# Seven column chunks become six, with the edge tiles in nine segments: a GNN layer on one core

## The chip, the cores and the metric

One Trainium2 chip (trn2), one of its cores. The metric is the device time of one execution in microseconds. The engines are named as the profile names them: PE (TensorE, with PEld for its weight loads), DVE (VectorE), ACT (ScalarE), POOL (GpSimd) and SP (SyncE, which here only issues DMAs).

## What is computed

6250 nodes with 128 features, 200,000 edges; the destinations `dst` are sorted and crowd at small numbers (a uniform variable squared), the sources `src` are random.

```python
h = jnp.maximum(_layernorm(x, axis=-1), 0.0)
# inside the layer:
H = _gelu(X @ W1.T + b1)
X_src = H[src]
W_tar = _gelu(X_src @ WA.T) @ WB.T                       # [edges, 4]
cross = X_src[:, :, None] * W_tar[:, None, :]            # [edges, 128, 4]
agg = _gelu(jax.ops.segment_sum(cross, dst, num_segments=num_nodes))
out_edge = jnp.einsum('ehm,em->eh', agg[dst], W_tar)
cnt = jax.ops.segment_sum(ones, dst, num_segments=num_nodes)
agg_node = jax.ops.segment_sum(out_edge, dst, num_segments=num_nodes)
agg_node = agg_node / jnp.maximum(cnt, 1.0)[:, None]
feat = _gelu(jnp.concatenate([agg_node, H], axis=1))
out = x + (feat @ W2.T + b2)
```

The heavy part is the sum over edges: for each destination, the sum of its sources' products H x W_tar (4 x 128 numbers), of W_tar, and the number of edges.

## The kernel before

**Prologue.** For 13 groups of up to four node tiles (128 nodes each) the kernel makes H, W_tar and the products, and stores them twice in HBM: as rows of `node_table` for the gathers, and as `product_parts`, 49 blocks of 128 sources, each product split into three bf16 parts (388 KB a block). Between these steps DVE computes keys for the edge tiles (`chunk_keys`, one call for each chunk in loop passes 6 to 12).

**Two ways to sum.** The edges stand in tiles of 128, in order of destination.

- *Gathered part*, destinations from D0 = 1792: POOL gathers the 128 source rows of a tile from `node_table` into a ring of 18 (L590). Two tiles are a gather group: DVE makes `eq` (L951) and `mask` (L960), PE sums the group into PSUM (L1244, L1247), DVE adds the result to an accumulator in SBUF (L972). 367 groups. An f32 matmul of L1244 stands as two records in the trace.
- *Dense part*, destinations below D0, cut into column chunks at `EDGE`: 100 columns, five times 298, and 202. For a chunk the kernel first counts how many edges lead from each of the 49 x 128 sources to each column: for every edge tile DVE makes a one-hot of source block and column (`hots`, L992), ACT a one-hot of the source inside its block (L713, L718), and PE multiplies the two (L1266). One to six tiles (`GSZ`) are accumulated in PSUM as a count group, which DVE then adds to the count table (`add_counts`, L984) at a column read from `base_c`; the table's window for a group is `CWS` = 8 or 10 columns wide. Then PE multiplies every source block with its slice of the table: a *unit* is 12 matmuls of the chunk's full width (3 parts x 4 mixes, L1281) and two of half of it (L1285). A chunk has 49 units, and SP loads one block of `product_parts` for each into a ring of four (L466).

**Stages and slots.** `schedule()` writes the order by hand. Stage 0 has 30 slots without units, which count the last chunk. Stages 1 to 7 have 49 slots, one unit each, and take the chunks from the last (202 columns) down to the first (100 columns); stage s runs the units of one chunk and counts the tiles of the next, spread over slots 2 to 45. The gather groups are dealt to the stages by `GATHERS` = 30, 55, 55, 55, 55, 54, 52, 11. In every slot PE and DVE take the gather groups first, then the count groups, and PE then its unit; each engine runs in that order, with semaphores between them. DVE's ring of one-hots has `HA` = 6 tiles, ACT's two batches of four (`HB`), PSUM two banks for count groups, and `make_eq` may run three groups ahead of PE.

**Stage ends.** ACT evacuates four PSUM banks (L724, L726), SP stores the chunk's columns, DVE takes the largest of its sums (L1045). In the last stage DVE also reduces the whole count table of chunk 0 to its largest entry (L1049) at slot 0, ahead of that slot's gather groups, and at slot 24 checks that every group fits its window (`check_bounds`, L1001 to L1036); if one does not, a general path runs at the end. After the last stage come the weights of each node, and 13 output pieces.

Of the kernel before, what the change touches and what calls it, by code (L numbers as in the profile page):

```python
# [8 lines left out]
D = 128  # L9
MIX = 4  # L10
# [21 lines left out]
CW = max(CWS)  # L32
BW = max(WIDE) + CW
GROUPS = [(TO[k] - FROM[k]) // GSZ[k] for k in range(K)]
ORDER = list(range(K - 1, -1, -1))
TILE0 = {k: sum(TO[j] - FROM[j] for j in ORDER[:ORDER.index(k)]) for k in ORDER}
GROUP0 = {k: sum(GROUPS[j] for j in ORDER[:ORDER.index(k)]) for k in ORDER}
CTT = sum(TO[k] - FROM[k] for k in range(K))
CGG = sum(GROUPS)
EXACT = 256  # L40
# [4 lines left out]
G0 = 830  # L45
# [24 lines left out]
GATHERS = [30, 55, 55, 55, 55, 54, 52, 11]  # L70
# [41 lines left out]
def gnn_kernel(nc, x, src_e, dst_e, dst_g, w1t, b1, wat, wbt, w2t, b2, out):  # L112
# [10 lines left out]
    with ctx:  # L123
# [28 lines left out]
        dn = at(HALF, MIX * D0).rearrange("p (m n) -> p m n", m=MIX)  # L152
# [82 lines left out]
        S0 = max(TO[k] - FROM[k] for k in range(K))  # L235
# [9 lines left out]
        assert 2 * CGG <= MIX * max(WIDE) and NG <= CGG and CWS[K - 2:] == [CWS[K - 1]] * 2  # L245
# [15 lines left out]
        x_own = at(0, NT * D).rearrange("p (a d) -> p a d", d=D)  # L261
# [362 lines left out]
        def _(act):  # L624
# [105 lines left out]
            for i, slot in enumerate(SLOTS):  # L730
                for k, j in slot.counts:
                    for t in range(GSZ[k]):
                        first_slot.setdefault((TILE0[k] + GSZ[k] * j + t) // HB, i)
            made = 0
            for i, slot in enumerate(SLOTS):
                s = slot.stage
                k = K - s
                if s >= 2 and slot.at == 0:
# [6 lines left out]
                    if b >= 2:  # L745
                        clear(b % 2, NT - AB, NT)
# [54 lines left out]
        def _(v):  # L801
# [77 lines left out]
            for c in range(NCH + 5):  # L879
# [11 lines left out]
                if 6 <= c < 6 + K:  # L891
                    chunk_keys(ORDER[c - 6])
                if c == 6 + K:
# [81 lines left out]
            def add_counts(k, j):  # L975
                cg = GROUP0[k] + j
                v.wait_ge(counted, TILE0[k] + GSZ[k] * (j + 1))
                if j == 0:
                    v.wait_ge(counts_clear[k % 2], count_wait(k))
                if cg > 0:  # L980
                    v.wait_ge(counts_added, cg)
                w = CWS[k]
                to = counts[k % 2][:, :, bass.ds(starts_c.pop(cg), w)]
                nc.vector.tensor_tensor(to, to, ps[:, 1 + cg % 2, 0:NT * w].rearrange("p (a w) -> p a w", w=w),  # L984
                                        ALU.add).then_inc(counts_added, 1)

            def hots(k, j):
                for t in range(GSZ[k]):
                    ct = TILE0[k] + GSZ[k] * j + t
# [374 lines left out]
```

## Time and profile before

| | |
|---|---|
| median of 3 runs | 1483.17 us (1481.41 to 1487.4) |
| the profiled execution | 1484.14 us, span 1482.4 us |
| PE busy | 1166.7 us (79% of the span), 8452 matmuls |
| DVE busy | 996.0 us (67%), 2905 instructions |
| ACT busy | 644.5 us (43%) |
| POOL busy | 845.9 us (57%) |
| DMA moved | 238.41 MB, mean 161 GB/s |

How to read it: a stage begins with the first L1281 of its chunk. By that, stage 0 runs from 218 to 309 us of the span, stages 1 to 7 from there to 1405.6, and the tail takes 76.8 us. PE's busy time counts matmuls by their modelled ends, which overlap, so a price is better taken from the starts of neighbouring instructions where nothing waits.

### The profile page before, as it was taken

What the parts mean: (1) busy time and instruction counts of PE and PEld (TensorE: products, weight loads), DVE (VectorE), ACT (ScalarE), POOL (GpSimd) and SP (SyncE); (2) the same over time, 40 slices, a digit from 0 to 9 for tenths busy, and PEclk for the clock granted to TensorE, in tenths of its full rate; (3) what the DMA queues carried; (4) which work ended last, traced back from release to release, by engine and by line L of the source; (5) the groups of instructions that cost most, each with busy time, mean ns of one, the idle gap of its engine ahead of it and who ended that gap; (6) DMA issues with size and microseconds to landing.
All of it is one profiled execution on the core that took longest, in us unless ns stands there. A gap on an engine that the chain in (4) does not pass through costs nothing.

```text
span 1482.4 us, 27769 instructions
## 1 busy us (share of the span) xinstructions
PE 1166.7 (79%) x8452; PEld 825.1 (56%) x8452; DVE 996.0 (67%) x2905; ACT 644.5 (43%) x1415; POOL 845.9 (57%) x845
## 2 busy tenths in 40 slices
PE   4655207787878898889897998989999899986638
PEld 2434204456656666666665666656666676655614
DVE  8979457766775566556665777758888577754047
ACT  5655343423333333234441554537766567620025
POOL 4756566665666666666666566655555556540026
PEclk9766555578999999999999999999999999987759
DMA  5243442245555555565565665565555656578742
GB/s 198 108 164 159 177 176 49 49 125 151 157 175 159 177 177 157 167 189 160 155 175 156 172 174 158 164 175 160 154 155 163 174 161 174 160 185 275 271 117 80
DMA packets 98626, 238.41 MB, mean 161 GB/s; under 512 B 22644, under 2 KB 36291, under 8 KB 96533
## 3 DMA queue, kind: packets, MB, share of 16 engines
q1 hardware_dynamic: 74990, 183.96, 39.5%
q0 software_dynamic: 23488, 52.66, 14.3%
q8 instruction: 71, 1.16, 0.3%
q14 instruction: 77, 0.63, 0.1%
HBM read 203.19 MB, written 33.36 MB: 160 GB/s over the span
## 4 chain that ended last, share of the span: by engine, by line
PE 59%; DVE 10%; issue 10%; DMA 8%; POOL 4%; another core or an unknown queue 4%; ACT 2%; DVEq 2%; SPq 0%; ACTq 0%; POOLq 0%
PE ps L1281 25%; PE ps L1266 16%; PE ps L1244 11%; DMA q<-product_parts 3%; DMA product_parts<-big 3%; PE ps L1247 3%; POOL big L578 2%; PE ps L1285 2%; DVE big L984 2%; DVE q L992 1%; DVE big L915 1%; DVE big L972 1%; ACT big L686 1%; DVE mask L960 1%
## 5 line engine op out<-in xcount | busy, mean ns | idle before, releaser
L590 POOL DMA_INDIRECT q<-node_table,src_g x734 | 702.1, 957 | 451.2 <-PE ps L1247 201.8
L1281 PE MATMUL ps<-big,q 128*128 128x298 bf16 (+2 forms) x4116 | 571.0, 282 | 47.9 <-DMA q<-product_parts 29.4
L1281 PEld LDWEIGHTS ps<-big,q 128*128 128x128 bf16 x4116 | 366.1, 102 | 140.1 <-DMA q<-product_parts 33.4
L984 DVE TENSOR_TENSOR big<-big,ps 128x490 f32 (+1 forms) x434 | 276.3, 637 | 194.4 <-PE ps L1266 133.3
L718 ACT ACTIVATE hot_b<-off_b,ones 128x512 bf16<-128x512 bf16 x231 | 166.5, 721 | 508.9 <-PE ps L1266 402.9
L992 DVE TENSOR_SCALAR q<-iota_a,q 128x490 bf16<-128x490 f16 (+1 forms) x922 | 293.8, 363 | 45.5 <-PE ps L1266 16.1
L1244 PE MATMUL ps<-mask,q 128*128 128x96 f32 x1468 | 250.3, 296 | 94.0 <-DVE mask L960 59.1
L1266 PE MATMUL ps<-q,hot_b 128*128 128x490 bf16 (+1 forms) x922 | 264.6, 381 | 53.5 <-issue 31.1
L713 ACT ACTIVATE off_b<-iota_b,q 128x128 bf16<-128x128 bf16 x922 | 294.0, 389 | 6.2
L1244 PEld LDWEIGHTS ps<-mask,q 128*128 128x128 f32 x1468 | 215.7, 208 | 137.0 <-DVE mask L960 71.1
L972 DVE TENSOR_TENSOR big<-big,ps 128x120 f32 x367 | 101.4, 276 | 110.8 <-PE ps L1247 55.5
L1285 PE MATMUL ps<-big,q 128*128 128x149 bf16 (+2 forms) x686 | 154.8, 227 | 0.0
L1266 PEld LDWEIGHTS ps<-q,hot_b 128*128 128x128 bf16 x922 | 73.3, 97 | 138.6 <-issue 51.0
L960 DVE TENSOR_TENSOR mask<-eq,q 128x192 f32<-128x192 bf16 x367 | 129.5, 353 | 1.5 <-issue 0.9
L1285 PEld LDWEIGHTS ps<-big,q 128*128 128x128 bf16 x686 | 69.6, 102 | 35.3 <-issue 2.1
L951 DVE TENSOR_TENSOR eq<-iota,dloc_g 128x48 bf16<-128x48 f32 x367 | 73.6, 201 | 22.5 <-PE ps L1247 14.8
L578 POOL TENSOR_TENSOR big<-big 128x2048 f32<-128x2048 f32 (+1 forms) x13 | 62.4, 4796 | 37.8 <-DVE big L915 37.8
L1247 PE MATMUL ps<-eq,q 128*13 128x24 bf16 x734 | 75.7, 177 | 0.7 <-issue 0.7
L1247 PEld LDWEIGHTS ps<-eq,q 128*13 128x13 bf16 x734 | 35.9, 88 | 39.3 <-issue 9.0
L679 ACT ACTIVATE big<-big 128x2048 bf16<-128x2048 f32 (+1 forms) x13 | 23.6, 1812 | 78.5 <-DMA product_parts<-big 48.4
L915 DVE TENSOR_TENSOR big<-big 128x2048 bf16<-128x2048 f32 (+1 forms) x13 | 28.2, 2168 | 39.4 <-ACT big L686 39.4
L1222 PE MATMUL ps<-wb_sb,big 128*128 128x4 f32 x98 | 18.5, 311 | 44.8 <-DVE big L903 44.8
(125 smaller groups left out, 694.9 us busy)
## 6 DMA issues: line engine op xcount, KB each, us to landing
q<-product_parts SPq DMA_DIRECT2D x343, 388.0 KB
product_parts<-big SPq DMA_DIRECT2D x12, 1552.0 KB, 5.7
q<-node_table,src_g POOLq DMA_INDIRECT x734
node_table<-big SPq DMA_DIRECT2D x12, 280.0 KB, 2.8
own_part<-big SPq DMA_DIRECT2D x12, 256.0 KB, 2.8
big<-own_part SPq DMA_DIRECT2D x3, 1024.0 KB, 8.8
dense_columns<-q SPq DMA_DIRECT2D x5, 596.0 KB
big<-dense_columns SPq DMA_DIRECT2D x5, 596.0 KB, 5.7
```

What stands on the lines that cost most here:

```text
L590: pool.indirect_dma_start(out=ring[:, t % R, :], out_offset=None, in_=table, in_offset=bass.IndirectOffsetOnAxis(ap=src_g[:, t:t + 1], axi ...
L713: last = nc.scalar.activation(off_b[:, i, :], iota_b[:, :], ACT.Abs, bias=nkey_b[:, t:t + 1])
L718: nc.scalar.activation(hot_b[:, b % 2, 0:n, :], off_b[:, 0:n, :], ACT.Relu, bias=ones[:, :], scale=-1.0).then_inc(hot_b_ready, 1)
L960: nc.vector.tensor_tensor(mask[:, g % MB, :, :, :], eq[:, g % MB, :, None, :].to_broadcast([P, G, MIX, W]), ring[:, s:s + G, D:D + MIX][:, ...
L972: nc.vector.tensor_tensor(to, to, group_psum(g, 0, SLOT) .rearrange("p (m w) -> p m w", w=W), ALU.add).then_inc(added, 1)
L984: nc.vector.tensor_tensor(to, to, ps[:, 1 + cg % 2, 0:NT * w].rearrange("p (a w) -> p a w", w=w), ALU.add).then_inc(counts_added, 1)
L992: nc.vector.tensor_scalar(hot_a[:, ct % HA, 0:NT * CWS[k]], iota_a[:, 0:NT * CWS[k]], key_a[:, ct:ct + 1], None, ALU.is_equal).then_inc(ho ...
L1244: nc.tensor.matmul(o[:, 0:MIX * W], ring[:, s + t, 0:D], mask[:, b, t, :, :], start=(t == 0), stop=(t == G - 1))
L1247: last = nc.tensor.matmul(o[0:NP, MIX * W:SLOT], ring_b[:, s + t, TP:TP + NP], eq[:, b, t, :], start=(t == 0), stop=(t == G - 1))
L1266: nc.tensor.matmul(ps[:, 1 + cg % 2, 0:NT * CWS[k]], hot_b[:, ct // HB % 2, ct % HB, :], hot_a[:, ct % HA, 0:NT * CWS[k]], start=(t == 0), ...
L1281: last = nc.tensor.matmul(ps[:, 3 + m, 0:n], c[:, LEAD + P * (MIX * part + m):LEAD + P * (MIX * part + m + 1)], counts[k % 2][:, a, 0:n], ...
L1285: nc.tensor.matmul(ps[:, 3 + m, n:n + n // 2], c[:, 0:P], counts[k % 2][:, a, n // 2 * m:n // 2 * (m + 1)], start=False, stop=False)
```

## The change

The dense part now ends at destination 1664 instead of 1792 (13 node tiles instead of 14) and has six chunks: 164 columns, which come first, and five times 300. So there are six dense stages after stage 0, and the last one has 300 columns. The 128 destinations between go to the gathered part, which grows from 367 to 382 groups. `GATHERS` deals them as 32, 60, 60, 60, 66, 70, 34.

The edge tiles of a chunk are cut into segments, each with its own group size and window, where before a chunk had one size. The totals fall from 922 tiles in 434 groups to 883 in 393. Counted beside the stages 0 to 5 there are now 54, 94, 106, 122, 156 and 351 tiles in 54, 74, 53, 61, 67 and 84 groups; before, beside the stages 0 to 6, 61, 91, 100, 116, 140, 210 and 204 tiles in 61, 91, 50, 58, 70, 70 and 34 groups. `chunk_keys` is called nine times, in loop passes 6 to 14. `buf(k)` names the count buffer so that the first chunk counted still uses buffer 0; the last chunk's is now buffer 1, and the dense results go to buffer 0.

```diff
-EDGE = [0, 100, 398, 696, 994, 1292, 1590, 1792]
+EDGE = [0, 300, 600, 900, 1200, 1500, 1664]
-FROM = [0, 191, 388, 514, 617, 704, 782]
-TO = [204, 401, 528, 630, 717, 795, 843]
-GSZ = [6, 3, 2, 2, 2, 1, 1]
-CWS = [10, 10, 10, 10, 10, 8, 8]
+class Seg:
+    def __init__(self, k, lo, hi, g, cw):
+        self.k, self.lo, self.hi, self.g, self.cw = k, lo, hi, g, cw
+        self.n, self.ng = hi - lo, (hi - lo) // g
...
+SEGS = [Seg(5, 759, 813, 1, 8),
+        Seg(4, 718, 772, 1, 8), Seg(4, 678, 718, 2, 10),
+        Seg(3, 586, 692, 2, 10),
+        Seg(2, 478, 600, 2, 10),
+        Seg(1, 402, 492, 2, 10), Seg(1, 336, 402, 3, 10),
+        Seg(0, 198, 351, 3, 10), Seg(0, 0, 198, 6, 10)]
...
+def buf(k):
+    return (K - 1 - k) % 2
...
+GROUPS = {k: [Group(seg, j) for seg in SEGS if seg.k == k for j in range(seg.ng)] for k in range(K)}
...
-G0 = 830
+G0 = 800
...
-GATHERS = [30, 55, 55, 55, 55, 54, 52, 11]
+GATHERS = [32, 60, 60, 60, 66, 70, 34]
...
-            counts = [(k, j) for j in share(GROUPS[k], q - first, last - first)] if k >= 0 else []
+            counts = [GROUPS[k][j] for j in share(len(GROUPS[k]), q - first, last - first)] if k >= 0 else []
...
-                if 6 <= c < 6 + K:
-                    chunk_keys(ORDER[c - 6])
-                if c == 6 + K:
+                if 6 <= c < 6 + len(SEGS):
+                    chunk_keys(SEGS[c - 6])
+                if c == 6 + len(SEGS):
                     chained()
                     nc.vector.memset(done[:, :], 0.0).then_inc(keys_ready, 1)
...
-            def hots(k, j):
-                for t in range(GSZ[k]):
-                    ct = TILE0[k] + GSZ[k] * j + t
+            def hots(group):
+                for ct in group.tiles:
                     if ct >= HA:
                         v.wait_ge(counted, ct - HA + 1)
...
                 if s == K and slot.at == 0:
                     v.wait_ge(counts_added, CGG)
-                    nc.vector.tensor_reduce(most_p[:, :], counts[0][:, :, 0:WIDE[0]], axis=AX.XY, op=ALU.max)\
+                    nc.vector.tensor_reduce(most_p[:, :], counts[buf(0)][:, :, 0:WIDE[0]], axis=AX.XY, op=ALU.max)\
                         .then_inc(most_ready, 1)
```

The lines of the changed kernel that answer to those before: L951 is L979, L960 is L988, L972 is L1000, L984 is L1011, L992 is L1018, L1045 is L1071, L1049 is L1075, L1244 is L1270, L1247 is L1273, L1266 is L1291, L1281 is L1306, L1285 is L1310.

Three places show what the tables do to the order. First DVE, in the stage that counts chunk 0, where its first destinations are counted in groups of six tiles. Before, one slot and the start of the next (a TENSOR_LOAD fetches a column into a register):

```order
L945 TENSOR_LOAD base_g
L951 TENSOR_TENSOR eq<-iota,dloc_g 128x48
L960 TENSOR_TENSOR mask<-eq,q 128x192
L945 TENSOR_LOAD base_c
L992 TENSOR_SCALAR q<-iota_a,q 128x490 x6
L984 ISA
L984 TENSOR_TENSOR big<-big,ps 128x49x10
L945 TENSOR_LOAD base_g
L951 TENSOR_TENSOR eq<-iota,dloc_g 128x48
```

One group of six one-hots and one addition stand between two gather groups. In the changed kernel, at the same destinations:

```order
L973 TENSOR_LOAD base_c
L1018 TENSOR_SCALAR q<-iota_a,q 128x490 x6
L1011 ISA
L1011 TENSOR_TENSOR big<-big,ps 128x49x10
L973 TENSOR_LOAD base_c
L1018 TENSOR_SCALAR q<-iota_a,q 128x490 x6
L1011 ISA
L1011 TENSOR_TENSOR big<-big,ps 128x49x10
L973 TENSOR_LOAD base_g
L979 TENSOR_TENSOR eq<-iota,dloc_g 128x48
L988 TENSOR_TENSOR mask<-eq,q 128x192
```

Two groups, twelve one-hots and two additions, now stand there. PE in the same slots, up to the first matmuls of the unit, before:

```order
L1244 MATMUL ps<-mask,q 128x96 x2
L1247 MATMUL ps<-eq,q 13x24 x2
L1266 MATMUL ps<-q,hot_b 128x490 x6
L1281 MATMUL ps<-big,q 128x298
L1285 MATMUL ps<-big,q 128x149
```

And after:

```order
L1270 MATMUL ps<-mask,q 128x96 x2
L1273 MATMUL ps<-eq,q 13x24 x2
L1270 MATMUL ps<-mask,q 128x96 x2
L1273 MATMUL ps<-eq,q 13x24 x2
L1291 MATMUL ps<-q,hot_b 128x490 x12
L1306 MATMUL ps<-big,q 128x300
L1310 MATMUL ps<-big,q 128x150
```

The slot carries twelve count tiles instead of six, and two or three slots in seven a second gather group, as this one does. Last, DVE at the turn into the last stage of the changed kernel:

```order
L1000 ISA
L1000 TENSOR_TENSOR big<-big,ps 128x5x24
L1075 TENSOR_REDUCE most_p<-big 128x1
L1071 TENSOR_REDUCE smax<-sstage 1x1
L973 TENSOR_LOAD base_g
L979 TENSOR_TENSOR eq<-iota,dloc_g 128x48
L988 TENSOR_TENSOR mask<-eq,q 128x192
```

The place of the reduction is the same as before, ahead of the first masks of the stage; what it reads has grown from 49 x 100 to 49 x 300 entries.

## Rows read from the trace of the kernel before

**Rows 1.** Stages 0 to 7: busy (count) of PE, PEld, DVE, ACT, POOL; PEclk, DMA share, GB/s.

```profile
218.00:309.00 91.00, 66.23 (x247) 37.05 (x247) 69.55 (x218) 35.27 (x81) 57.56 (x60) 0.50 0.21 48
309.00:473.90 164.90, 132.11 (x1109) 104.22 (x1107) 110.45 (x345) 46.68 (x110) 101.06 (x107) 0.92 0.57 161
473.90:641.50 167.60, 146.58 (x1117) 104.54 (x1117) 98.92 (x316) 57.67 (x139) 106.91 (x112) 1.00 0.56 170
641.50:813.40 171.90, 149.65 (x1132) 107.48 (x1133) 107.38 (x341) 65.90 (x159) 107.30 (x113) 0.97 0.58 165
813.40:977.90 164.50, 154.81 (x1156) 108.35 (x1156) 122.14 (x375) 77.88 (x189) 101.58 (x108) 0.99 0.61 170
977.90:1154.30 176.40, 166.43 (x1221) 114.06 (x1222) 137.99 (x443) 113.96 (x279) 103.60 (x109) 0.99 0.58 158
1154.30:1320.20 165.90, 160.56 (x1197) 112.50 (x1198) 119.83 (x394) 103.74 (x261) 99.46 (x105) 0.99 0.61 168
1320.20:1405.60 85.40, 55.09 (x752) 49.14 (x752) 23.21 (x96) 0.92 (x5) 6.18 (x7) 0.74 0.88 272
```

**Rows 2.** PE's timeline at the end of stage 6: start, us, instruction, count.

```profile
1308.65 1.42 PE L1266 MATMUL ps<-q,hot_b 128*128 128x490 bf16 x6
1309.91 0.29 PE L1281 MATMUL ps<-big,q 128*128 128x298 bf16 x1
...
1311.56 0.58 PE L1244 MATMUL ps<-mask,q 128*128 128x96 f32 x4
...
1312.21 0.30 PE L1281 MATMUL ps<-big,q 128*128 128x298 bf16 x1
```

**Rows 3.** PE's timeline in stage 1: one unit of 202 columns.

```profile
406.28 0.25 PE L1281 MATMUL ps<-big,q 128*128 128x202 bf16 x1
...
407.41 0.61 PE L1244 MATMUL ps<-mask,q 128*128 128x96 f32 x4
```

**Rows 4.** The end of stage 3, two stretches; columns as in rows 1.

```profile
804.80:811.20 6.40, 2.37 (x22) 1.85 (x20) 0.56 (x2) 0.00 (x0) 4.74 (x6) 1.00 0.45 120
811.20:818.00 6.80, 4.59 (x22) 3.24 (x23) 3.17 (x13) 5.26 (x15) 1.88 (x2) 0.50 0.40 96
```

**Rows 5.** DVE's timeline in stage 6.

```profile
1230.71 0.65 DVE L984 TENSOR_TENSOR big<-big,ps 128x490 f32 x1
1231.29 0.20 DVE L951 TENSOR_TENSOR eq<-iota,dloc_g 128x48 bf16<-128x48 f32 x1
...
1237.30 1.73 DVE L992 TENSOR_SCALAR q<-iota_a,q 128x490 bf16<-128x490 f16 x6
```

**Rows 6.** DVE's timeline at the turn from stage 6 to 7.

```profile
1310.80 0.20 DVE L951 TENSOR_TENSOR eq<-iota,dloc_g 128x48 bf16<-128x48 f32 x1
...
1312.67 0.21 DVE L951 TENSOR_TENSOR eq<-iota,dloc_g 128x48 bf16<-128x48 f32 x1
...
1315.42 5.25 DVE L1049 TENSOR_REDUCE most_p<-big 128x1 f32<-128x4900 bf16 x1
```

**Rows 7.** ACT's timeline in stage 6: two batches of one-hots.

```profile
1231.16 0.72 ACT L718 ACTIVATE hot_b<-off_b,ones 128x512 bf16<-128x512 bf16 x1
...
1233.22 0.72 ACT L718 ACTIVATE hot_b<-off_b,ones 128x512 bf16<-128x512 bf16 x1
```

**Rows 8.** POOL's timeline in stage 2: a gather that nothing held.

```profile
553.20 0.94 POOL L590 DMA_INDIRECT q<-node_table,src_g  x1 [0.30 <-issue]
```

**Rows 9.** Waits of the whole span: us in total, times, longest.

```profile
POOL q L590 <- PE ps L1247: 201.8, 167, 13.3
```

**Rows 10.** DVE's timeline in stage 7: the bounds check, first instruction and the one behind.

```profile
1342.23 2.83 DVE L1001 TENSOR_REDUCE q<-q 1x34 f32<-1x204 int32 x14
...
1355.37 0.18 DVE L951 TENSOR_TENSOR eq<-iota,dloc_g 128x48 bf16<-128x48 f32 x1
```

**Rows 11.** DVE's timeline in the prologue, loop passes 12 and 13.

```profile
140.95 3.19 DVE L850 TENSOR_SCALAR q<-q 128x34 f32<-128x34 f32 x1
...
160.60 2.29 DVE L915 TENSOR_TENSOR big<-big 128x2048 bf16<-128x2048 f32 x1 [7.45 <-ACT big L686]
```

More of the change, by code:

```diff
@@ L234, in gnn_kernel @@
         assert 3 * ET <= KEY0
-        S0 = max(TO[k] - FROM[k] for k in range(K))
+        S0 = max(seg.n for seg in SEGS)
         scr = [q[:, STAGE0 + S0 * i:STAGE0 + S0 * (i + 1)] for i in range(3)]
@@ L730, in _ @@
             for i, slot in enumerate(SLOTS):
-                for k, j in slot.counts:
-                    for t in range(GSZ[k]):
-                        first_slot.setdefault((TILE0[k] + GSZ[k] * j + t) // HB, i)
+                for group in slot.counts:
+                    for ct in group.tiles:
+                        first_slot.setdefault(ct // HB, i)
             made = 0
@@ L1059, in _ @@
                         add_group(pending_g.pop(0))
-                for k, j in slot.counts:
-                    cg = GROUP0[k] + j
-                    starts_c[cg] = column(regs_c[cg % 4], base_c[:, cg:cg + 1], WIDE[k])
-                    hots(k, j)
+                for group in slot.counts:
+                    cg = group.number
+                    starts_c[cg] = column(regs_c[cg % 4], base_c[:, cg:cg + 1], WIDE[group.k])
+                    hots(group)
                     if pending_c:
-                        add_counts(*pending_c)
-                    pending_c = (k, j)
+                        add_counts(pending_c)
+                    pending_c = group
                 if not slot.counts and pending_c:
-                    add_counts(*pending_c)
+                    add_counts(pending_c)
                     pending_c = None
@@ L1257, in _ @@
                     sum_group(group_psum(g, 0, SLOT), g % MB, G * g % R)
[L1258 to L1259 removed]
+                for group in slot.counts:
+                    cg, n = group.number, NT * group.cw
                     if cg >= 2:
                         pe.wait_ge(counts_added, cg - 1)
[L1262 to L1263 removed]
+                    for ct in group.tiles:
                         pe.wait_ge(hot_a_ready, ct + 1)
                         pe.wait_ge(hot_b_ready, ct // HB + 1)
[L1266 to L1268 removed]
+                        nc.tensor.matmul(ps[:, 1 + cg % 2, 0:n], hot_b[:, ct // HB % 2, ct % HB, :],
+                                         hot_a[:, ct % HA, 0:n], start=(ct == group.tiles[0]),
+                                         stop=(ct == group.tiles[-1])).then_inc(counted, 1)
                 if s >= 1:
@@ L1281, in _ @@
                             last = nc.tensor.matmul(ps[:, 3 + m, 0:n], c[:, LEAD + P * (MIX * part + m):LEAD + P * (MIX * part + m + 1)],
-                                                    counts[k % 2][:, a, 0:n], start=(a == 0 and part == 0),
+                                                    counts[buf(k)][:, a, 0:n], start=(a == 0 and part == 0),
                                                     stop=(a == NT - 1 and part == SPL - 1))
```

107 lines of the change are left out of this document (54 added, 53 removed).

## The prediction

> **What bounds the kernel now.** I read the table by stage first [rows 1]. A stage is one dense chunk: 49 slots, each with one unit of dense matmuls, the gather groups dealt to it, and counts for the next chunk. The reader should see that stages 2 to 6 (298 columns) take 164.5 to 176.4 us with PE busy 87 to 97%, at full clock, and that stage 7, the 100-column chunk, still takes 85.4 us with PE busy 55.1: there DMA moves 272 GB/s at a busy share of 0.88, because every chunk reads all 49 `product_parts` blocks whatever its width. Next come PE's prices, from starts in a stretch without waits [rows 2]: a 298-column unit 1311.56 - 1309.91 = 1.65 us, a gather group 1312.21 - 1311.56 = 0.65, a count tile (1309.91 - 1308.65) / 6 = 0.21. For the 202-column chunk a unit is 407.41 - 406.28 = 1.13 [rows 3]; on the line through the two, 164 columns cost 0.92 and 300 cost 1.66.
>
> Summed, PE needs in stage 2 49 x 1.65 + 55 x 0.65 + 100 x 0.21 = 137.7; in stages 3 to 6, with 116, 140, 210, 204 tiles and 55, 55, 54, 52 groups, 141.0, 146.0, 160.1, 157.5. Against the measured stages that leaves 29.9, 30.9, 18.5, 16.3 and 8.4 us of small stops, fewer as the stage fills. One of those in stage 3 is a stop of PE for 6.4 us, after which the clock stood at half for 6.8 us [rows 4].
>
> VectorE's prices [rows 5, 6]: a one-hot tile 1.73 / 6 = 0.29, a count addition 1231.29 - 1230.71 = 0.58, a gather group (1312.67 - 1310.80) / 2 = 0.93 (two eq, two masks, two additions between those starts). ScalarE makes four one-hots in 1233.22 - 1231.16 = 2.06, 0.515 each [rows 7]. Pool issues a gather every 0.94 + 0.30 = 1.24 when nothing holds it [rows 8], and it is often held: it waited 201.8 us in 167 places for PE to free ring slots [rows 9]. So PE, with VectorE close behind, bounds stages 2 to 6.
>
> **The change, stage by stage.** Seven dense stages become six; the eight stretches of [rows 1] sum to 1187.6 us, and I give each its new time.
>
> Stage 0 (91.0 before, half clock): 54 one-tile groups for 61, 32 gather groups for 30. At VectorE's prices -7 x 0.87 + 2 x 0.93 = -4.2; PE overlaps part, so 88.
>
> Stage 1 (164.9): neither engine is full (PE 132.1, VectorE 110.5), they wait on each other. Count groups fall from 91 to 74, 20 of them with a second tile: on VectorE -17 x 0.87 + 20 x 0.29 + 5 x 0.93 = -4.3. The unit falls by 0.21, 10.3 on PE. I take 157. From below Pool bounds it, 120 gathers x 1.24 = 149; from above a clock that stays at half longer, 180.
>
> Stages 2 to 4: sums 49 x 1.66 + 60 x 0.65 + 106 x 0.21 = 142.6, with 122 tiles 146.0, and with 66 groups and 156 tiles 157.0. Carrying stops of 28, 27 and 18 us gives 171, 173 and 175 (before 167.6, 171.9, 164.5). Pool's floor in stage 4, 132 x 1.24 = 164, is just covered.
>
> Stage 5 now counts all of chunk 0: 351 tiles in 84 groups beside 70 gather groups, and this is the term that matters. Slots 2 to 45 get 84 / 44 = 1.91 groups, in all slots 1.43 gather groups. In the first 26.7 slots (groups of three, 5.73 tiles) PE needs 1.66 + 0.93 + 1.20 = 3.79, VectorE 1.33 + 1.11 + 1.66 = 4.10. In the next 17.3 (groups of six, 11.5 tiles) PE needs 5.0, VectorE 1.33 + 1.11 + 3.32 = 5.76, ScalarE 11.45 x 0.515 = 5.90. So the bound passes from PE to VectorE and ScalarE. With 0.15 to 0.2 for handing over: 26.7 x 4.25 + 17.3 x 6.1 + 5 x 2.59 + 3 for the start = 235. From below PE alone, 81.3 + 45.5 + 73.7 = 200.5, say 205; from above VectorE waits each time for PE to take the six tiles that its ring holds, half a microsecond a slot more, 260.
>
> Stage 6, chunk 0 at 300 columns, replaces stage 6 and stage 7 (251.3 together): 49 x 1.66 + 34 x 0.65 = 103.4, and 4.5 for the turn between the chunks and small stops. It also uncovers two pieces of VectorE work that lay beside the DMA-bound stage. L1049 took 5.25 us for 4,900 elements [rows 6]; over 14,700 it takes 15.75. It began at 1315.42, 4.8 us ahead of the stage; so it ends 11 us into it, and PE's second slot now has a gather group whose mask is queued behind it: about 10 us of waiting. The bounds check held VectorE from 1342.23 to 1355.37 [rows 10]; with nine segments about 14, of which the two gather groups by which VectorE leads PE (some 6 us here) cover less than half: 8 more. Each such stop may cost PE half clock for 6.8 us as in [rows 4], 5 us together. 131, from 108 (both covered) to 150. DMA has one chunk's 49 blocks to load, about what stage 7 moved in 85.4 us, and 46 more gathers; it fits below.
>
> Ahead of the stages two more key calls fall on VectorE, at a place where it idled 7.45 us; the longest instruction of such a call took 3.19 [rows 11]. Taken at +1 (0 to 5). The tail has its thirteen output pieces as before, with a wider last evacuation: +1 (0 to 3).
>
> Sum: 88 + 157 + 171 + 173 + 175 + 235 + 131 = 1130, which is 57.6 below 1187.6. With +2 that is -55.6 on the profiled execution's 1484.1 (its span 1482.4 and 1.7 around it): 1428.5. The median of the runs is 1483.2, 1 us lower, within their spread. I predict 1429.
>
> One rule speaks against stage 5. In the trace, gathers do not lengthen when VectorE makes more one-hots: Pool's 112 gathers of stage 2 took 106.91 us (0.955 each) beside 100 tiles, the 105 of stage 6 99.46 (0.947) beside 204 [rows 1]. The Trainium skill ("SBUF — State Buffer", Who interferes with whom) says that a VectorE instruction of this kind (`tensor_scalar` in a two-port mode) and GpSimd exclude each other for the whole instruction. The trace does not agree to any size that matters here.
>
> **Rivals.** (1) *Gathers set the pace; slower.* Stages 1 to 4 all hold 55 gather groups and all take 164.5 to 171.9, though PE's need differs by 40 us. If a group costs 3.04 us (167.6 / 55), stages 1 to 3 take 182 each, stage 4 201, stage 5 stays at 235: 88 + 3 x 182 + 201 + 235 + 131 = 1201, and 1484.1 + 13.4 + 2 = 1500. Against it: Pool waits for PE, not PE for gathers [rows 9]. It decides if stage 2 passes 178. (2) *Stages 5 and 6 lighter.* VectorE and ScalarE run well ahead, both uncovered pieces are hidden: 205 and 110, so 1429 - 30 - 21 = 1378. For it: in stage 6 VectorE at 120 of 166 us was no hindrance. (3) *Heavier hand-overs.* 260 and 155: 1429 + 25 + 24 = 1478, no measurable change. (4) *One-hots block Pool.* Each gather waits out the one-hots: stage 5 140 x 1.24 + 351 x 0.29 = 275, stage 4 209, stages 2 and 3 180 and 184: 1429 + 40 + 34 + 9 + 11 = 1523. By the same sum stage 6 before would be 104 x 1.24 + 204 x 0.29 = 188, and it was 165.9; so almost excluded. By the skill's rule just named this is what would happen. (5) *The check at the end finds a group wider than its window* and the general path runs: some multiple of the time. On the reference's inputs no group spans more than 5 columns of 8 or 8 of 10, so 0.01.
>
> **How the numbers follow.** Forecast 0.70 (1395 to 1475), (1) 0.08, (2) 0.12, (3) 0.07, (4) 0.02, (5) 0.01. The likeliest stands: 1429. The range takes in the forecast and (2), 1378 to 1475. What a measurement of this kernel tells from no change is about 0.5%, 7 us, so faster means below 1476: 0.70 + 0.12 and a little of (3), 0.84; (3) for the rest, same 0.05; (1), (4), (5), slower 0.11.
>
> **What would show it.** Seven dense starts become six; stage 2 at 171, not 180. Stage 5 near 235 with VectorE busy about 220, and PE waiting there for one-hots of VectorE and ScalarE; near 205 means PE still bounds it, 260 that the hand-overs cost. In stage 6 a reduction of 15.75 us, then about 10 us of PE waiting for a mask, and again 8 us at the bounds check. The forecast fails most easily in stage 5, where every engine is within 20% of the bound, and in stage 1, where no engine is.

## The result: slower by 2.3%

The changed kernel takes 1518.38 us (median of 8 runs, 1515.14 to 1522.31), the kernel before, timed beside it, 1484.01 (8 runs, 1481.41 to 1487.8). The ratio is 1.023, 95% interval 1.0213 to 1.0248. The forecast was 1429 us, in a range of 1378 to 1475. The profiled execution has a span of 1515.0 us, 32.6 above the 1482.4 of before.

### The profile after, by stage

The first view is the table of engine busy times over seven stretches, one for each stage, from stage 0 on, then the tail. It answers to [rows 1]; the columns are the stretch, its length, the busy time and count of PE, PEld, DVE, ACT and POOL, the granted clock, the DMA share and GB/s.

```profile
216.60:311.10 94.50, 64.50 (x253) 39.03 (x254) 65.38 (x206) 31.30 (x71) 60.74 (x64) 0.50 0.21 49
311.10:487.90 176.80, 137.65 (x1142) 107.79 (x1141) 108.10 (x345) 48.67 (x116) 111.26 (x117) 0.85 0.53 155
487.90:673.75 185.85, 156.69 (x1152) 110.31 (x1153) 105.88 (x340) 61.58 (x149) 117.92 (x124) 0.96 0.54 157
673.75:852.70 178.95, 161.32 (x1168) 112.79 (x1169) 116.24 (x364) 67.95 (x164) 110.64 (x117) 0.95 0.56 158
852.70:1053.06 200.36, 174.31 (x1239) 117.37 (x1239) 131.72 (x422) 85.97 (x209) 126.62 (x133) 0.97 0.52 150
1053.06:1308.26 255.20, 216.37 (x1451) 138.22 (x1452) 202.22 (x645) 178.11 (x447) 135.03 (x142) 0.98 0.44 120
1308.26:1436.30 128.04, 111.86 (x890) 85.97 (x890) 49.93 (x172) 0.94 (x5) 50.92 (x53) 0.91 0.72 201
1436.30:1515.00 78.70, 42.24 (x176) 21.25 (x176) 41.96 (x49) 31.82 (x41) 35.34 (x18) 0.75 0.30 93
```

Set against the forecast:

| stage | before | forecast | rival (1) | after |
|---|---|---|---|---|
| 0 | 91.0 | 88 | 88 | 94.5 |
| 1 | 164.9 | 157 | 182 | 176.8 |
| 2 | 167.6 | 171 | 182 | 185.9 |
| 3 | 171.9 | 173 | 182 | 179.0 |
| 4 | 164.5 | 175 | 201 | 200.4 |
| 5 | 176.4 | 235 | 235 | 255.2 |
| 6 (6 and 7 before) | 251.3 | 131 | 131 | 128.0 |

The saved stage came out as forecast: 123 us went there. But stages 1 to 4 gained nothing and together cost 742.0 us instead of 668.9 before, 73 more, and stage 5 took 79 more. With +3.5 in stage 0, -1.4 ahead of it and +1.9 in the tail that is the 32.6. Against the forecast, stages 1 to 4 are 66 us too long and stage 5 is 20. Rival (1), gathers set the pace, had a chance of 0.08 and gave stages 1 to 4 nearly as they are.

The second view is the list of costliest groups: busy time, mean ns of one, idle time of the engine just before them and what ended most of it.

```profile
L619 POOL DMA_INDIRECT q<-node_table,src_g x764 | 731.6, 958 | 491.8 <-PE ps L1273 206.2
L1011 DVE TENSOR_TENSOR big<-big,ps 128x490 f32 (+1 forms) x393 | 251.7, 640 | 215.0 <-PE ps L1291 138.1
...
L1270 PE MATMUL ps<-mask,q 128*128 128x96 f32 x1528 | 269.6, 303 | 138.2 <-DVE mask L988 87.7
...
L988 DVE TENSOR_TENSOR mask<-eq,q 128x192 f32<-128x192 bf16 x382 | 134.8, 353 | 1.3 <-DVE eq L979 0.7
```

VectorE waits 215.0 us ahead of the count additions (L1011), mostly for PE; PE waits for VectorE's masks; Pool waits 206.2 us for PE, as in [rows 9]. And no mask waits for a gather to land: 1.3 us in all. On this page the gathers look hidden, as the forecast read them. The next view shows where they are not.

### A signal that comes late

Part of the timeline of the kernel after, stage 4: start, duration, engine, line, and in brackets the idle time ahead and who ended it; "remote" is a release that the trace can't place.

```profile
952.16 0.20 PE L1273 MATMUL ps<-eq,q 128*13 128x24 bf16 x2
...
952.29 0.59 PE L1291 MATMUL ps<-q,hot_b 128*128 128x490 bf16 x2
...
952.80 1.01 POOL L619 DMA_INDIRECT q<-node_table,src_g  x1 [0.30 <-issue]
...
953.10 0.59 PE L1291 MATMUL ps<-q,hot_b 128*128 128x490 bf16 x2 [0.22 <-issue]
...
955.38 0.72 ACT L747 ACTIVATE hot_b<-off_b,ones 128x512 bf16<-128x512 bf16 x1 [2.33 <-remote]
955.41 0.67 DVE L1011 TENSOR_TENSOR big<-big,ps 128x490 f32 x1 [2.16 <-remote]
955.49 0.94 POOL L619 DMA_INDIRECT q<-node_table,src_g  x1 [1.67 <-remote]
```

In the code all three wait, besides earlier work of their own engine, for PE alone: L747 and L1011 for counted tiles, L619 for a summed gather group. The count pair that L1011 adds ends at 952.88, the gather group that frees Pool's ring slots at 952.36. Yet all three engines go on together at 955.4, 2.5 us and more after the matmuls. I paired every count addition that waited over 0.2 us with the last matmul of its group: in stages 2, 3 and 4 the median from the matmul's end to the release is 2.21, 2.11 and 1.52 us (26, 30 and 27 waits). In the kernel before it is 2.31, 2.10 and 0.51, and the list of waits of its stage 2 had said so:

```profile
L984 DVE TENSOR_TENSOR big<-big,ps 128x490 f32 x50 | 33.6, 672 | 47.8 <-remote 32.6 <-PE ps L1266 15.1
```

So TensorE's signals are late in both kernels, though not in every stage: in stages 5 and 6 of the kernel before the medians are 0.05 and 0.04 us, with a gather every 1.6 us there against 1.5 in stages 2 and 3.

The trace also records when a signal arrives. Ahead of the release above TensorE had ended a unit at 951.22, a gather group at 952.36 and count tiles at 952.67, 952.88, 953.47 and 953.69. These six signals arrive in that order between 955.15 and 955.36, the last four 0.034 us apart: they come in a burst, as if they had been held up. Of the 1,402 arrivals of these three kinds that the trace holds (157 of the signals are not in it), 419 stand within 0.06 us of the one before; in the run with plain loads below it is 2 of 1,562. A matmul's end is modelled in the trace, so late matmuls would look alike; but TensorE went on in the meantime to the matmuls of the next unit, from 953.53 on. The other way the signals are prompt: in stages 1 to 4 TensorE stood over 0.2 us ahead of a mask of VectorE 56 times, and in 53 of them it went on 0.06 us after the mask's end.

The runs below say what makes the signals late, and what it costs.

### The profile page after: what moved, and what is told of

The parts are those of the page before. It is cut to its first block, busy times and chain, and to the rows that moved or that the text cites. A ratio compares the mean times of both kernels' runs of the same rounds, so it can differ in the third digit from the quotient of the medians.

```text
span 1515.0 us, 26272 instructions
## 1 busy us (share of the span) xinstructions
PE 1155.6 (76%) x7817; PEld 798.7 (53%) x7817; DVE 993.5 (66%) x2895; ACT 618.2 (41%) x1353; POOL 874.2 (58%) x875
## 3 DMA queue, kind: packets, MB, share of 16 engines
q0 software_dynamic: 24448, 54.81, 14.2%
## 4 chain that ended last, share of the span: by engine, by line
PE 60%; issue 12%; DVE 12%; ACT 4%; POOL 4%; DMA 4%; another core or an unknown queue 2%; DVEq 2%; POOLq 0%; SPq 0%; ACTq 0%
PE ps L1306 25%; PE ps L1291 15%; PE ps L1270 12%; PE ps L1273 3%; POOL big L607 3%; PE ps L1310 2%; DVE big L1011 2%; DMA product_parts<-big 1%; DVE big L943 1%; ACT big L715 1%; ACT hot_b L747 1%; DVE big L1000 1%; DVE mask L988 1%; DVE q L1018 1%
## 5 line engine op out<-in xcount | busy, mean ns | idle before, releaser
L619 POOL DMA_INDIRECT q<-node_table,src_g x764 | 731.6, 958 | 491.8 <-PE ps L1273 206.2
L1306 PE MATMUL ps<-big,q 128*128 128x300 bf16 (+1 forms) x3528 | 537.8, 294 | 26.6 <-issue 15.4
L1011 DVE TENSOR_TENSOR big<-big,ps 128x490 f32 (+1 forms) x393 | 251.7, 640 | 215.0 <-PE ps L1291 138.1
L1306 PEld LDWEIGHTS ps<-big,q 128*128 128x128 bf16 x3528 | 329.5, 102 | 118.0 <-issue 23.6
L747 ACT ACTIVATE hot_b<-off_b,ones 128x512 bf16<-128x512 bf16 (+1 forms) x221 | 159.4, 721 | 540.2 <-PE ps L1291 416.6
L1270 PE MATMUL ps<-mask,q 128*128 128x96 f32 x1528 | 269.6, 303 | 138.2 <-DVE mask L988 87.7
L1270 PEld LDWEIGHTS ps<-mask,q 128*128 128x128 f32 x1528 | 229.2, 211 | 187.5 <-DVE mask L988 101.7
L1291 PE MATMUL ps<-q,hot_b 128*128 128x490 bf16 (+1 forms) x883 | 257.1, 387 | 70.7 <-issue 40.0
L1018 DVE TENSOR_SCALAR q<-iota_a,q 128x490 bf16<-128x490 f16 (+1 forms) x883 | 279.5, 363 | 40.4 <-issue 15.6
L742 ACT ACTIVATE off_b<-iota_b,q 128x128 bf16<-128x128 bf16 x883 | 281.6, 389 | 6.1
L1000 DVE TENSOR_TENSOR big<-big,ps 128x120 f32 x382 | 105.7, 277 | 122.7 <-PE ps L1273 60.2
L1291 PEld LDWEIGHTS ps<-q,hot_b 128*128 128x128 bf16 x883 | 72.6, 97 | 166.5 <-issue 83.4
L1310 PE MATMUL ps<-big,q 128*128 128x150 bf16 (+1 forms) x588 | 136.1, 232 | 0.0
L988 DVE TENSOR_TENSOR mask<-eq,q 128x192 f32<-128x192 bf16 x382 | 134.8, 353 | 1.3 <-DVE eq L979 0.7
L979 DVE TENSOR_TENSOR eq<-iota,dloc_g 128x48 bf16<-128x48 f32 x382 | 77.1, 202 | 34.6 <-PE ps L1273 23.9
L1273 PE MATMUL ps<-eq,q 128*13 128x24 bf16 x764 | 78.8, 177 | 2.2 <-issue 2.2
L1310 PEld LDWEIGHTS ps<-big,q 128*128 128x128 bf16 x588 | 59.7, 102 | 34.3 <-issue 3.7
L1273 PEld LDWEIGHTS ps<-eq,q 128*13 128x13 bf16 x764 | 37.4, 88 | 42.6 <-issue 12.1
```

Of the source, the lines that this page charges most:

```text
L619: pool.indirect_dma_start(out=ring[:, t % R, :], out_offset=None, in_=table, in_offset=bass.IndirectOffsetOnAxis(ap=src_g[:, t:t + 1], axi ...
L742: last = nc.scalar.activation(off_b[:, i, :], iota_b[:, :], ACT.Abs, bias=nkey_b[:, t:t + 1])
L747: nc.scalar.activation(hot_b[:, b % 2, 0:n, :], off_b[:, 0:n, :], ACT.Relu, bias=ones[:, :], scale=-1.0).then_inc(hot_b_ready, 1)
L988: nc.vector.tensor_tensor(mask[:, g % MB, :, :, :], eq[:, g % MB, :, None, :].to_broadcast([P, G, MIX, W]), ring[:, s:s + G, D:D + MIX][:, ...
L1000: nc.vector.tensor_tensor(to, to, group_psum(g, 0, SLOT) .rearrange("p (m w) -> p m w", w=W), ALU.add).then_inc(added, 1)
L1011: nc.vector.tensor_tensor(to, to, ps[:, 1 + group.number % 2, 0:NT * w] .rearrange("p (a w) -> p a w", w=w), ALU.add).then_inc(counts_adde ...
```

## The experiments

Runs made together share a chip and the runs of the kernel before. On some chips that kernel took up to 1504 us, so I give each run as its ratio to it, and "on the footing of 1484" means ratio x 1484. The changed kernel, which was not timed again on these chips, is then at 1518.

### Where the gathers stand, the ring, and the order of the turns

Four runs to tell a pace of the gathers (P), turns between VectorE and TensorE (H) and the forecast's sum (S) apart.

```diff
-GATHERS = [32, 60, 60, 60, 66, 70, 34]
+GATHERS = [32, 50, 50, 50, 50, 50, 100]
```

> The changed kernel with 50 groups of gathers in each of the dense stages 1 to 5 (instead of 60, 60, 60, 66, 70) and 100 in the last (instead of 34). Theory P (one pace of 3.0 us per group, set by the gathers and their ring of 18 tiles): stages 1 to 5 lose 66 groups x 3.0 = 198 us, the last stage takes 100 x 3.0 = 300 instead of 128: 1492 us in all. Theory H (VectorE and TensorE take turns in program order, and a slot with two groups of gathers or two groups of counts makes each wait for the other): stages 1 to 5 lose about 96 (to 160, 165, 165, 175, 235), the last stage has no counts and grows by 66 groups at hardly more than TensorE's own price, 0.65 us, so by 40: 1460 us. Theory S (the forecast's sum: TensorE's own work and a fixed remainder): each group costs 0.65 us wherever it stands: 1518 us, no change.

1539.48 us, ratio 1.0273 (1.0244 to 1.0302), 1525 on the footing of 1484: the time hardly changes (7 us more, and the intervals of the two ratios touch). But the stages do:

```profile
311.20:461.50 150.30, 119.12 (x1082) 92.32 (x1081) 100.63 (x315) 48.69 (x116) 92.08 (x97) 0.92 0.58 172
461.50:622.60 161.10, 143.57 (x1092) 103.15 (x1092) 98.64 (x310) 61.53 (x149) 98.87 (x105) 0.97 0.59 173
622.60:778.70 156.10, 144.19 (x1108) 103.43 (x1108) 106.69 (x334) 67.97 (x164) 96.13 (x101) 0.98 0.61 176
778.70:934.30 155.60, 151.90 (x1143) 106.73 (x1144) 119.45 (x374) 86.01 (x209) 93.38 (x98) 0.99 0.61 174
...
1174.50:1457.60 283.10, 209.10 (x1276) 148.78 (x1274) 87.91 (x358) 0.01 (x1) 173.72 (x182) 0.76 0.46 122
```

Stages 1 to 4 lose 119 us for 46 groups less, 2.6 us each, and the last stage, which has no counts at all, takes 155 more for 66 groups, 2.3 each. TensorE's own price is 0.65. All three theories fail in part: the total stays, as S said, but at four times the price per group that S gave.

```diff
-R = 18
+R = 14
```

> The changed kernel with a ring of 14 gathered tiles instead of 18, nothing else. Theory P (ring and landing time of the gathers set the pace): the pace per group goes to 3.0 x 18/14 = 3.9 us and stages 1 to 4 from 743 to about 950 us: 1720 us. Theories H and S: the gathers land well ahead of their use, and the time stays within 15 us of 1518.

1533.79 us (a single run) beside 1499.74, ratio 1.023: no change, stages 1 to 4 at 179.1, 184.4, 186.7 and 202.8. The depth of the ring and the landing time do not set the pace, and P falls in that form.

The order on VectorE, for the changed kernel (the same edit for the kernel before):

```diff
-                        add_group(pending_g.pop(0))
-                        add_group(pending_g.pop(0))
+                        due += [pending_g.pop(0), pending_g.pop(0)]
...
                 for group in slot.counts:
...
+                    if len(pending_c) == 2:
+                        add_counts(pending_c.pop(0))
                     hots(group)
-                    if pending_c:
-                        add_counts(pending_c)
-                    pending_c = group
+                    pending_c.append(group)
+                while due:
+                    add_group(due.pop(0))
...
```

> The changed kernel with another order on VectorE alone: the sums of a count group are added one group later (behind the masks of the next slot and two groups after their one-hots), and the sums of gathered groups are added behind the slot's one-hots instead of ahead of them. No work is added or removed. Theory H: the stops of TensorE at masks and one-hots shrink, stages 1 to 4 fall from 743 to about 680 us and stage 5 by some 10: 1445 us. Theories P and S: nothing changes, 1518 us within 10.

> The kernel before with the same new order on VectorE. Theory H: half of what stages 1 to 3 take above TensorE's own work (39, 26 and 25 us) goes: about 1443 us. Theories P and S: 1484 us within 10. If both this and the run on the changed kernel gain alike, the order is a cost of both kernels and explains the difference only as far as the stages 1 to 4 of the changed kernel gain more.

1534.85 us, ratio 1.0254 (1.0219 to 1.029), and for the kernel before 1493.67 us, ratio 0.9979 (0.9957 to 1.0001). Neither moved by what H asked for. It is not the order of the turns.

### Without the gathers

```diff
+def kept(t):
+    return t < R or t % G == 0
...
-            for t in range(TG):
+            for t in filter(kept, range(TG)):
```

(for no gathers at all the second line returns `t < R`; VectorE's waits count the gathers that are kept), and for the plain loads

```diff
-                pool.indirect_dma_start(
-                    out=ring[:, t % R, :], out_offset=None, in_=table,
-                    in_offset=bass.IndirectOffsetOnAxis(ap=src_g[:, t:t + 1], axis=0),
+                pool.dma_start(
+                    out=ring[:, t % R, :], in_=table[P * (t % NT):P * (t % NT) + P, :],
```

> The changed kernel with every second tile's gather left out (from the 19th tile on; TensorE and VectorE work on what lies in the ring, so all their instructions stay). Theory G: a gather costs Pool's 1.25 us wherever it stands, because it holds the others up while it runs; stages 1 to 4 and 6 are 2.5 us per group of two gathers and some 30 us each, and without half of the gathers they fall to TensorE's own sums and its other stops: to about 132, 147, 158, 168, 208 and 100 in stages 1 to 6, 1305 us in all. Theory D: the gathers themselves are hidden, and a group costs 3 us because of the turns that VectorE and TensorE take for its mask and its sums; these all stay: 1518 us within 15 (times the ratio of the chip, some per cent).

> The changed kernel with each gather replaced by a plain load of 128 neighbouring rows of the same table into the same ring tile, issued by the same engine in the same place; the bytes stay, the rows are the wrong ones. Theory G, if the work on Pool for the 128 single rows is what holds the others up: between 1305 and 1400 us. If the bytes or the landing are what counts: unchanged, 1518 us. Theory D: unchanged.

> The changed kernel with all gathers after the first 18 left out, all else in place. Theory G: no lower than with half of the gathers, about 1290 to 1305 us, TensorE's own sums. Theory D: 1518 us within 15.

> The kernel before with all gathers after the first 18 left out. Theory G: its stages fall to TensorE's own sums too, 126, 142, 147, 152, 164, 159 and 60 to 70 us: 1340 us, so that without gathers the changed kernel is the faster one by 30 to 50 us, as forecast, and the 15 groups that it adds take that and more. Theory D: 1484 us, and the changed kernel stays the slower one.

| run | us | ratio (95%) | on the footing of 1484 |
|---|---|---|---|
| half of the gathers | 1326.3 | 0.8897 (0.8843 to 0.8952) | 1320 |
| plain loads, same bytes | 1325.78 | 0.8894 (0.8865 to 0.8923) | 1320 |
| no gathers | 1322.24 | 0.887 (0.8817 to 0.8923) | 1316 |
| kernel before, no gathers | 1365.5 | 0.916 (0.9116 to 0.9205) | 1359 |

Theory D falls. Theory G holds in that the gathers are the price; its figures were 11 to 26 us too low, since stages 5 and 6 of the changed kernel fell only to 232.6 and 128.6, not to 208 and 100, and stages 1 and 7 of the kernel before only to 136.9 and 86.5, not to 126 and 60 to 70. The gathers cost the changed kernel 1518 - 1316 = 202 us, though every instruction of the other engines is still there; they cost the kernel before 1484 - 1359 = 125. Without them the changed kernel is 43 us faster, where the forecast had 55; the gathers take 77 more from it, and 77 - 43 is the 34 that it lost. The stages 1 to 6 of the changed kernel without gathers:

```profile
299.30:427.20 127.90, 114.92 (x1142) 91.88 (x1141) 104.69 (x345) 48.67 (x116) 0.00 (x0) 0.98 0.54 151
427.20:571.60 144.40, 144.18 (x1155) 108.23 (x1154) 102.00 (x340) 61.60 (x149) 0.00 (x0) 1.00 0.49 139
571.60:720.00 148.40, 148.07 (x1169) 109.19 (x1169) 111.06 (x364) 67.96 (x164) 0.00 (x0) 1.00 0.48 137
720.00:880.50 160.50, 159.95 (x1238) 116.33 (x1239) 127.61 (x422) 85.94 (x209) 0.00 (x0) 1.00 0.44 127
880.50:1113.10 232.60, 210.78 (x1452) 135.29 (x1453) 194.35 (x645) 178.12 (x447) 0.00 (x0) 1.00 0.31 88
1113.10:1241.70 128.60, 110.66 (x890) 85.80 (x890) 50.70 (x172) 0.93 (x4) 0.00 (x0) 0.92 0.62 170
```

In stages 2 to 4 PE is now busy all but half a microsecond, at full clock, and the stages lie 2 to 3.5 us above the forecast's sums of PE's work (142.6, 146.0, 157.0). The stops that the forecast carried along were the gathers' price.

The kernel before without gathers takes 136.9, 138.8, 142.4, 150.3, 164.2 and 158.5 us in its stages 1 to 6. So the gathers cost it 100 us in stages 1 to 4 and 20 in stages 5 and 6, which PE fills best. The changed kernel has 26 more groups in its stages 1 to 4, since 15 are new and there is one stage less: there the gathers cost it 161 us, in stage 5 23, and in stage 0 11 (before none). Not all of the 161 us are waits: 63 of them stand as busy time of PE (630.0 us against 567.1 for the same matmuls), with a granted clock of 0.85, 0.96, 0.95 and 0.97 against 0.98 and 1.00.

With the plain loads the signals are prompt. The timeline of that run, same columns:

```profile
605.09 0.59 PE L1290 MATMUL ps<-q,hot_b 128*128 128x490 bf16 x2
...
605.45 1.06 POOL L619 DMA_DIRECT2D q<-node_table  x2 [1.68 <-PE ps L1272]
...
605.78 0.72 ACT L746 ACTIVATE hot_b<-off_b,ones 128x512 bf16<-128x512 bf16 x1 [3.45 <-PE ps L1290]
605.83 0.67 DVE L1010 TENSOR_TENSOR big<-big,ps 128x490 f32 x1 [0.46 <-PE ps L1290]
```

The pair ends at 605.68, ScalarE and VectorE go on 0.1 us later, and the trace names PE as the releaser. From matmul to release the median is 0.04 or 0.05 us in every stage with counts of these four runs. The loads moved as many packets and bytes as the gathers (24,448 and 54.81 MB).

### How much is too much, and moving it

> The changed kernel with every fourth tile's gather left out (from the 19th tile on), all else in place: between all gathers (1518 us) and half of them (1322 us on the same footing, no dearer than none). Theory R (a stage takes the greater of its own sum, as without gathers, and 1.25 us per gather and some 30 us): 90 gathers in stage 2 come to 142 us against its own 144, 99 in stage 4 to 154 against 160, so the cost of the gathers is gone already: 1325 to 1335 us. If each gather adds the same price (half of them saved all, so at least 0.5 us for each of 764): about 1420 us.

The same edit with `t % (2 * G) != 2 * G - 1`. 1365.1 us (a single run) beside 1503.59, ratio 0.908, 1347: a quarter of the gathers less takes away 171 of the 202 us. That is 12 us above the range of theory R and far from the 1420 of a fixed price each. So the price does not go with the number of gathers; it sets in when they come close together. Stages 1 to 4 take 149.0, 149.2, 153.0 and 168.5, between 5 and 21 us above those without gathers, and the matmul-to-release medians there are 0.04 to 0.33 us.

> The kernel before with gathers moved from stages 1 to 4 to its last stage: 51, 52, 52, 52 instead of 55 groups each, and 24 in the last stage instead of 11; nothing else. Theory R: stages 1 to 4 are 2.5 us per group and 30, so they lose 13 groups x 2.5 = 32 us; the last stage has room up to (86 - 30) / 2.5 = 22 groups and pays some 5 us: 1457 us, faster by about 1.8%. Theory T (the total number of gathers counts, not where they stand, as moving them to the last stage of the changed kernel may suggest): 1484 us.

> The changed kernel with 52 groups of gathers in each of stages 1 to 4 (instead of 60, 60, 60, 66), 100 in stage 5 (instead of 70), which its 351 count tiles make long anyway, and 42 in the last (instead of 34). Theory R: stages 1 to 4 lose 38 groups x 2.5 = 95 us, stage 5 goes from 255 to 2.5 x 100 + 30 = 280, the last from 128 to about 135: 1455 us, faster than both kernels by some 2 to 4%. Theory T: 1518 us.

> Six chunks as in the changed kernel, but the dense part kept at 1792 columns as before (the first chunk 292 wide instead of 164, 84 count tiles in stage 0 instead of 54), so that no edge moves to the gathers: 367 groups instead of 382, set at 30, 50, 50, 50, 50, 95, 42. Theory R: stage 0 about 113 us (84 count groups, VectorE), stages 1 to 4 about 160, 161, 156, 156 (the 50 groups of the run with fewer gathers), stage 5 about 268, the last 133: 1443 us, faster than both. Theory T: 15 groups x 2.5 = 37 us off the changed kernel, and some 20 for stage 0: 1500 us.

```diff
-GATHERS = [30, 55, 55, 55, 55, 54, 52, 11]
+GATHERS = [30, 51, 52, 52, 52, 54, 52, 24]
```

```diff
-GATHERS = [32, 60, 60, 60, 66, 70, 34]
+GATHERS = [32, 52, 52, 52, 52, 100, 42]
```

```diff
-EDGE = [0, 300, 600, 900, 1200, 1500, 1664]
+EDGE = [0, 300, 600, 900, 1200, 1500, 1792]
...
-SEGS = [Seg(5, 759, 813, 1, 8),
+SEGS = [Seg(5, 759, 843, 1, 8),
...
-G0 = 800
+G0 = 830
...
-GATHERS = [32, 60, 60, 60, 66, 70, 34]
+GATHERS = [30, 50, 50, 50, 50, 95, 42]
```

The kernel before with 13 groups moved to its last stage takes 1471.33 us, ratio 0.9791 (0.9768 to 0.9815): 1453 on the footing of 1484 where 1457 was expected, and **faster than both kernels** (clear of no change; whether by more than 2% the interval leaves open). The changed kernel with its gathers moved takes 1505.92, ratio 1.0022 (1.0004 to 1.004): faster than the changed kernel by 2%, but not by the expected 4, and no faster than the kernel before. Six chunks with 1792 dense columns take 1477.87, ratio 0.9857 (0.9827 to 0.9888), 1463 where 1443 was expected: with its gathers placed so, a kernel of six chunks is 1.4% faster than the kernel before, but not faster than that with its own gathers moved.

Stages 1 to 4 of these six kernels lie within 7 us of 2.5 us per group (two gathers at the 1.24 of [rows 8]) and 30:

| groups | 2.5 x groups + 30 | measured in stages 1 to 4 |
|---|---|---|
| 50 | 155 | 150.3, 161.1, 156.1, 155.6 (first run); 152.6, 159.7, 156.6, 155.5 (1792 columns) |
| 51, 52 | 157.5, 160 | 157.3, 160.7, 161.6, 163.7 (before, moved); 156.7, 161.3, 166.7, 161.5 (after, moved) |
| 55 | 167.5 | 164.9, 167.6, 171.9, 164.5 (before) |
| 60, 66 | 180, 195 | 176.8, 185.9, 179.0, 200.4 (after) |

What missed was the room in stage 5: with 100 groups it took 317.4 us and with 95 it took 306.2, not 280 and 268, 2.0 to 2.1 us for each group added; and the last stage took 148.3 and 143.3 with 42 groups instead of 135 and 133. Stage 5 had some room beside VectorE's one-hots, but it was used up: from no gathers (232.6) to 50 groups (240.2 in the first run) and 70 (255.2) a group costs 0.15 and 0.75 us, and only from there on 2. Only the 100-column stage of the kernel before, whose time its loads set (DMA share 0.88 in [rows 1]), took 13 groups for 6.4 us (91.8 against 85.4).

### What in a gather costs it

```diff
-                    in_offset=bass.IndirectOffsetOnAxis(ap=src_g[:, t:t + 1], axis=0),
+                    in_offset=bass.IndirectOffsetOnAxis(ap=src_g[:, t % 2:t % 2 + 1], axis=0),
```

> The changed kernel with its gathers in place, but each reads one of the same two lists of 128 rows (those of the first two tiles) instead of its own. If the random rows in memory cost the others their time: near the plain loads, 1326 us on the same footing. If the form of the gather on Pool costs it: unchanged, 1518 us within 15.

```diff
...
+                for c0 in (0, ROW // 2):
+                    pool.dma_start(
+                        out=ring[:, t % R, c0:c0 + ROW // 2],
+                        in_=table[P * (t % NT):P * (t % NT) + P, c0:c0 + ROW // 2],
+                    ).then_inc(gathered[t % R], 16)
...
```

> Plain loads of neighbouring rows as in the run with plain loads, but each tile in two loads of half a row, so that Pool issues two per tile at 0.53 us each, 2.1 us per group of two tiles where the gathers take 2.5, with the same bytes. If it is Pool's busy time from one transfer to the next that holds the signals up: most of the 195 us come back, 1480 us or more. If only the indirect form does: 1326 us within 25.

With the same rows each time 1540.67 us, ratio 1.0289 (1.0219 to 1.0358): the price stays, so it does not take new rows for each gather. With split plain loads 1326.41, ratio 0.8858 (0.8794 to 0.8922): no price, though Pool is busy with these loads for 811.7 us where the gathers took 731.6, and issues twice as many. So it is not Pool's being busy nor the number of transfers. What is left is the indirect form, when issued at about the rate of these stages, or that the 128 rows of one gather lie scattered: the same two lists are scattered too, and no run gathers neighbouring rows. The totals of waits, in us, number and longest, of the changed kernel:

```profile
POOL q L619 <- PE ps L1273: 206.2, 130, 8.7
...
DVE big L1011 <- PE ps L1291: 138.1, 107, 2.8
...
POOL q L619 <- remote: 113.1, 76, 2.0
ACT hot_b L747 <- remote: 103.9, 25, 10.0
```

and with the split loads:

```profile
POOL q L620 <- PE ps L1274: 189.6, 130, 12.4
...
DVE big L1012 <- PE ps L1292: 71.4, 95, 2.1
```

VectorE's wait for counts that is put down to PE is halved. The "remote" waits stand among the longest of the changed kernel and no longer among those of this run.

## Why the prediction was wrong

- **The step that failed** is "Carrying stops of 28, 27 and 18 us" in stages 2 to 4, and the same thought in stage 1. The remainder above PE's sum was taken for small stops that stay as they are, so that five or eleven more gather groups cost PE's 0.65 us each. Without gathers the remainder is 2 to 3.5 us in stages 2 to 4, and stage 1 falls to 127.9; it was the price of the gathers, and each more group costs 2.5. Measured 176.8, 185.9, 179.0, 200.4 against 157, 171, 173, 175.
- **What bounds the kernel** was therefore misread: "PE, with VectorE close behind" holds only once the gathers are thinned out, and nearly in stages 5 and 6 of the kernel before, where they cost 12 and 7 us. That Pool waits for PE [rows 9] was read as proof that gathers are hidden. A queue that is full shows only that its consumer is late, and here the consumer was late because of the gathers. The hint in rival (1), that stages 1 to 4 all took 165 to 172 us [rows 1] though PE's need differed by some 36 (110 in stage 1 by the forecast's prices, 146.0 in stage 4), was right and was given 0.08.
- **Rival (1)** had the place and the size: 182, 182, 182, 201 against 176.8, 185.9, 179.0, 200.4, and stage 2 passed its 178. Its price, 3.04 us a group, holds the fixed 30 us as well; the runs give 2.5 and 30.
- **Stage 5**: forecast 235, measured 255.2. Without gathers it is 232.6, so the turns between VectorE, ScalarE and PE were sized about rightly (VectorE busy 202 us, forecast "about 220"), and the 20 us are the gathers again. Rival (3), heavier hand-overs at 260, came near the figure for another cause.
- **Stage 6** was right: 128.0 for 131. The maximum over chunk 0 took 15.46 us (forecast 15.75), and PE waited 7.74 us for the mask queued behind it (forecast about 10):

```profile
1302.40 15.46 DVE L1075 TENSOR_REDUCE most_p<-big 128x1 f32<-128x14700 bf16 x1
```

```profile
1318.65 1.17 PE L1270 MATMUL ps<-mask,q 128*128 128x96 f32 x4 [7.74 <-DVE mask L988]
```

  PE's wait for masks in the whole stage is 11.9 us, so the bounds check cost about 4 and not 8. The two waits are 6 us short of the forecast and the rest of the stage is 3 us over, so part of the fit is luck.
- **Stage 0** came out 6.5 us above the forecast, 94.5 for 88; without gathers it is 83.4, so the 32 groups there cost too, which the 30 of the kernel before did not. Ahead of the stages -1.4 and in the tail +1.9, against +1 and +1.
- **Rival (4)**, one-hots that block Pool, did not happen: a gather took 135.03 / 142 = 0.951 us beside the 351 one-hot tiles of stage 5 and 111.26 / 117 = 0.951 beside the 94 of stage 1. The blocking goes the other way, from gathers to everyone who waits for PE. The Trainium skill ("SBUF — State Buffer", SBUF: two separate sides) says that a DMA cannot be slowed by a compute operation, and vice versa. For 764 plain loads of 70 KB the runs agree (1326 us with them, 1322 without). With gathers the engines do slow down, by 202 us; whether at SBUF, whose ports that rule speaks of, or elsewhere, no run shows.
- Rivals (2) and (5) did not happen.

What stays open is how the gathers hold up TensorE's signals: the trace shows no instruction between the matmul's end and the release, and no run here took the gather apart. That late signals carry the whole 202 us is likely but not shown. They come and go with it in the traces that I paired, but the new order on VectorE did not get any of it back, 63 us of the loss in stages 1 to 4 are busy time of PE, and TensorE's own pauses without a named releaser ("issue", 12% of the changed kernel's chain of waits and 6% without gathers) go with the gathers as well.

## What to carry to other kernels

A stage time that is the same in stages of different load points to a resource of its own: fit it (here 2.5 us per gather group and 30) before carrying it along as small stops, and leave the suspected work out once on the chip to see its price. An engine that waits for free slots is not thereby hidden; ask whether the one it waits for is late on its account. Work that has such a price is best placed in a stage which something else bounds, as the 13 groups were that went to the stage bound by its loads and made the kernel before 2.1% faster. Measure that room first: stage 5 of the changed kernel was also bound elsewhere and had none beyond 70 groups.

## What the runs showed of the hardware

- TensorE's signals reached VectorE, ScalarE and Pool 1.5 to 2.2 us (medians of stages 2 to 4, up to 4.1) after the end of the matmul while Pool issued an indirect gather of 128 rows of 560 bytes every 1.5 us on average, and 0.04 or 0.05 us after it with half as many gathers or with plain loads of the same bytes. With three quarters of them 85% of the price was gone. The mean rate alone does not decide: with a gather every 1.6 us, stages 5 and 6 of the kernel before had medians of 0.05 and 0.04.
- The late signals arrived in bursts, 0.034 us apart: 419 of 1,402 recorded arrivals within 0.06 us of the one before, with plain loads 2 of 1,562. Signals to TensorE were prompt beside them (0.06 us in 53 of 56 waits ahead of masks).
- Pool issued a plain load of 128 neighbouring rows every 0.53 us, a gather every 1.25.
- The granted clock of stage 1 was 0.85 with all gathers and 0.98 without: PE's stops there also cost clock.
